# Window pooling sums its softmax on TensorE in PSUM, and memory attention signals its ramps ahead of its other constants

## The diff under test

Pooling: GpSimd's block is gone. TensorE adds the nine raised tiles by multiplying each with the identity (fp32) and accumulating over the nine in PSUM, four banks of 484 columns; behind all of those it adds in the same way, into the other four banks, the nine products that VectorE now writes into two alternating buffers of `work`. VectorE's nine additions are gone. Reciprocal and final product go in four quarters, read from PSUM, and each quarter is signalled, so that its transposes can start.

Memory attention: GpSimd makes the two ramps first and raises `made`; the memsets and selections follow, and `made` is raised a second time behind them. VectorE still waits for 1, TensorE now for 2.

```diff
--- before.py
+++ after.py
@@ -107,7 +107,7 @@
         loads, projected, copied = s.sem("loads"), s.sem("projected"), s.sem("copied")
         summed, squashed, scored, kept = s.sem("summed"), s.sem("squashed"), s.sem("scored"), s.sem("kept")
         shifted, raised, done, steps_v = s.sem("shifted"), s.sem("raised"), s.sem("done"), s.sem("steps_v")
-        totalled = s.sem("totalled")
+        weighted, totalled, added = s.sem("weighted"), s.sem("totalled"), s.sem("added")
         turned, steps_z, v_ready = s.sem("turned"), s.sem("steps_z"), s.sem("v_ready")
         block = s.block()
 
@@ -141,10 +141,26 @@
                                            work[:, w % 2, 2 * c:2 * c + 2, :], start=True, stop=True)
                 ins.then_inc(scored, 1)
 
-            pe.wait_ge(done, 1)
             pe.wait_ge(kept, WIN)
+            for w in range(WIN):
+                pe.wait_ge(raised, w + 1)
+                for c in range(4):
+                    ins = nc.tensor.matmul(proj[:, c, 0:2 * T], g.ident[:], score[:, w, 2 * c:2 * c + 2, :],
+                                           start=(w == 0), stop=(w == WIN - 1), skip_group_check=True)
+                    if w == WIN - 1:
+                        ins.then_inc(totalled, 1)
+            for w in range(WIN):
+                pe.wait_ge(weighted, w + 1)
+                for c in range(4):
+                    ins = nc.tensor.matmul(proj[:, 4 + c, 0:2 * T], g.ident[:], work[:, w % 2, 2 * c:2 * c + 2, :],
+                                           start=(w == 0), stop=(w == WIN - 1), skip_group_check=True)
+                    if c == 3 or w == WIN - 1:
+                        ins.then_inc(added, 1)
+
             for t in range(HB * 2):
                 b, half = divmod(t, 2)
+                if t % 4 == 0:
+                    pe.wait_ge(done, t // 4 + 1)
                 ins = nc.tensor.transpose(proj[0:TP, t // 4, P * (t % 4):P * (t % 4) + P],
                                           num[:, b, TP * half:TP * half + TP], g.ident[:])
                 if t % 4 == 3:
@@ -201,25 +217,18 @@
                     st.then(nc.vector.tensor_tensor(top[:], score[:, 0] if w == 3 else top[:], score[:, w - 2], ALU.max))
             for w in range(WIN):
                 nc.vector.tensor_tensor(score[:, w], score[:, w], top[:], ALU.subtract).then_inc(shifted, 1)
-            dve.wait_ge(raised, 1)
-            st.then(nc.vector.tensor_tensor(num[:], score[:, 0], xT[:, :, 0:T], ALU.mult))
-            for w in range(1, WIN):
+            for w in range(WIN):
                 dve.wait_ge(raised, w + 1)
-                st.then(nc.vector.tensor_tensor(work[:, 0], score[:, w], xT[:, :, w:w + T], ALU.mult))
-                st.then(nc.vector.tensor_tensor(num[:], num[:], work[:, 0], ALU.add))
-            dve.wait_ge(totalled, WIN - 1)
-            st.then(nc.vector.reciprocal(den[:], den[:]))
-            nc.vector.tensor_tensor(num[:], num[:], den[:], ALU.mult).then_inc(done, 1)
-
-        @block.gpsimd
-        def _(pool):
-            for w in range(1, WIN):
-                pool.wait_ge(raised, w + 1)
                 if w > 1:
-                    pool.wait_ge(totalled, w - 1)
-                nc.gpsimd.tensor_tensor(den[:], score[:, 0] if w == 1 else den[:], score[:, w],
-                                        ALU.add).then_inc(totalled, 1)
-
+                    dve.wait_ge(added, w - 1)
+                nc.vector.tensor_tensor(work[:, w % 2], score[:, w], xT[:, :, w:w + T], ALU.mult).then_inc(weighted, 1)
+            for c in range(4):
+                two = slice(2 * c, 2 * c + 2)
+                dve.wait_ge(totalled, c + 1)
+                st.then(nc.vector.reciprocal(den[:, two], proj[:, c, 0:2 * T].rearrange("p (b t) -> p b t", b=2)))
+                dve.wait_ge(added, WIN - 1 + c + 1)
+                nc.vector.tensor_tensor(num[:, two], proj[:, 4 + c, 0:2 * T].rearrange("p (b t) -> p b t", b=2),
+                                        den[:, two], ALU.mult).then_inc(done, 1)
 
 
 def normalise(nc, g, name, src=None, kept=None, fetch=None):
@@ -1563,10 +1572,16 @@
         @block.gpsimd
         def _(pool):
             st = Steps(pool, steps_p)
-            for t in (pick_e, pick_d, eye, future):
-                st.done(nc.gpsimd.memset(t[:], 0.0))
             st.done(nc.gpsimd.iota(step_i[:], pattern=[[32, KEYS], [0, TOP]], base=0, channel_multiplier=0))
             st.then(nc.gpsimd.iota(ramp_i[:], pattern=[[0, TILES], [1, TOP]], base=0, channel_multiplier=0))
+            pool.sem_inc(made, 1)
+            for t in (eye, future, pick_e, pick_d):
+                st.done(nc.gpsimd.memset(t[:], 0.0))
+            st.sync()
+            st.then(nc.gpsimd.affine_select(out=eye[:], in_=eye[:], compare_op=ALU.not_equal, fill=1.0,
+                                            base=0, pattern=[[-1, TP]], channel_multiplier=1))
+            st.then(nc.gpsimd.affine_select(out=future[:], in_=future[:], compare_op=ALU.is_ge, fill=LOW,
+                                            base=0, pattern=[[-1, TP]], channel_multiplier=1))
             for part in range(3):
                 st.then(nc.gpsimd.affine_select(out=pick_e[:], in_=pick_e[:], compare_op=ALU.not_equal, fill=1.0,
                                                 base=-32 * part, pattern=[[0, 8], [-1, 32]], channel_multiplier=1))
@@ -1582,10 +1597,6 @@
                 st.then(nc.gpsimd.affine_select(out=half, in_=half, compare_op=ALU.not_equal, fill=1.0,
                                                 base=-KEYS, pattern=[[-8, 8], [-1, 8], [0, 32]],
                                                 channel_multiplier=1))
-            st.then(nc.gpsimd.affine_select(out=eye[:], in_=eye[:], compare_op=ALU.not_equal, fill=1.0,
-                                            base=0, pattern=[[-1, TP]], channel_multiplier=1))
-            st.then(nc.gpsimd.affine_select(out=future[:], in_=future[:], compare_op=ALU.is_ge, fill=LOW,
-                                            base=0, pattern=[[-1, TP]], channel_multiplier=1))
             pool.sem_inc(made, 1)
 
             def split(m, parity, st):
@@ -1780,7 +1791,7 @@
             pe.wait_ge(folded, 3)
             find_sims(0, 0, 0, m1)
             find_sims(1, 1, 0, m2)
-            pe.wait_ge(made, 1)
+            pe.wait_ge(made, 2)
             for part in range(4):
                 if part == 0:
                     pe.wait_ge(split_ready, 1)
```

## The program it belongs to

```python
WIN = 9
score = jnp.einsum('nwsu,u->nws', jnp.tanh(qry[:, :, None, :] + key + b), v)
weight = jax.nn.softmax(score, axis=2)
out = jnp.einsum('nwsc,nws->nwc', x_win, weight)
```

```python
scores, idx = jax.lax.top_k(sim, PK_TOPK)
index = (idx0[..., :, None] + idx1[..., None, :])
score = (scores[0][..., :, None] + scores[1][..., None, :])
final_scores, pk_idx = jax.lax.top_k(score, FINAL_TOPK)
k = jnp.einsum('bnhk,bnhkd->bnhd', kv_scores, keys_table[ind])
```

## The kernel as it stood

| | us |
|---|---|
| median of 3 runs (lowest to highest) | 6556.88 (6551.8 to 6565.74) |
| the profiled execution: its own time, its span | 6571.17, 6569.3 |
| busy: PE, DVE, ACT, POOL | 5304.2, 4933.2, 2425.6, 1037.3 |
| mean granted TensorE clock, share of full speed | 0.851 |
| pooling, first subtraction to VectorE's last product | 71.36 to 174.6 |
| pooling, last copy out | about 179.1 |
| memory attention, first instructions of its block | 1906.4 |

### Its profile

One profiled execution on the slowest core, in us unless ns is written; L12 is line 12 of the kernel. 1 busy time (PEld: TensorE's weight loads), 2 busy tenths in 40 slices (PEclk: granted clock), 3 DMA queues, 4 the chain that ended last, 5 costly groups with the idle time before them and its releaser, 6 DMA issues. The chain is left out here.

```text
span 6569.3 us, 109379 instructions
## 1 busy us (share of the span) xinstructions
PE 5304.2 (81%) x32505; PEld 3071.1 (47%) x32505; DVE 4933.2 (75%) x13563; ACT 2425.6 (37%) x5684; POOL 1037.3 (16%) x1046
## 2 busy tenths in 40 slices
PE   2465663344559999999999999999999888877868
PEld 1222233222344444444444444444444488866767
DVE  8698998655658888888888888888888544456643
ACT  3323210000215555455454554545555322232333
POOL 2000000487111112111111121111111100002000
PEclk6588885567759999999999999999999855588979
DMA  0000000000001121211212211121111000000000
GB/s 7 2 0 0 0 16 3 3 4 5 3 25 45 43 67 42 55 45 53 55 42 56 55 42 55 43 60 49 45 54 53 21 5 5 4 6 5 0 12 6
DMA packets 202382, 179.08 MB, mean 27 GB/s; under 512 B 45490, under 2 KB 195956, under 8 KB 201460
## 3 DMA queue, kind: packets, MB, share of 16 engines
q1 hardware_dynamic: 192628, 170.53, 9.6%
q0 software_dynamic: 9216, 2.08, 0.5%
HBM read 147.30 MB, written 25.22 MB: 26 GB/s over the span
## 5 line engine op out<-in xcount | busy, mean ns | idle before, releaser
L1643 PE MATMUL me_kv<-me_weight,me_table 128*128 128x484 f32 x4096 | 2076.0, 588 | 0.0
L1914 DVE SCALAR_TENSOR_TENSOR me_weight<-me_d_bank,me_raw 128x484 f32<-128x484 f32 x2048 | 1344.9, 657 | 433.5 <-PE me_d_bank L1634 177.1
L1814 ACT ACTIVATE me_raw<-me_e_bank 128x484 f32<-128x484 f32 x2048 | 1172.5, 573 | 1176.6 <-PE me_e_bank L1626 1149.2
L1643 PEld LDWEIGHTS me_kv<-me_weight,me_table 128*128 128x128 f32 x4096 | 705.1, 190 | 232.2 <-ACT me_kvT L1847 42.1
L1626 PE MATMUL me_e_bank<-me_mov_e,me_pick_e 120*128 120x484 bf16 x2048 | 760.4, 371 | 26.1 <-issue 11.3
L1634 PE MATMUL me_d_bank<-me_mov_d,me_pick_d 128*128 128x484 bf16 x2048 | 756.8, 370 | 0.4 <-DVE me_weight L1914 0.3
L1634 PEld LDWEIGHTS me_d_bank<-me_mov_d,me_pick_d 128*128 128x128 bf16 x2048 | 202.8, 99 | 636.5 <-issue 484.1
L1597 POOL TENSOR_TENSOR me_shift<-me_lowest,me_log_total 121x4 f32<-121x4 f32 x64 | 13.7, 214 | 2606.2 <-ACT me_log_total L1836 2606.2
L1198 PE MATMUL gw_sums<-gw_spread,gw_row_hot 128*121 128x320 f32 x576 | 200.7, 517 | 275.7 <-DVE gw_spread L1247 275.7
L1626 PEld LDWEIGHTS me_e_bank<-me_mov_e,me_pick_e 120*128 120x128 bf16 x2048 | 199.4, 97 | 476.5 <-issue 392.0
L2191 PE MATMUL rc_sum<-rc_a,rc_w 128*128 128x16 bf16 x11568 | 355.7, 174 | 65.8 <-issue 51.5
(11 more groups left out here) (636 smaller groups left out, 9108.5 us busy)
## 6 DMA issues: line engine op xcount, KB each, us to landing
me_mov_e<-me_firsts SPq DMA_DIRECT2D x512, 181.5 KB
me_mov_e<-me_seconds SPq DMA_DIRECT2D x512, 45.4 KB
me_table<-in_memory SPq DMA_DIRECT2D x32, 512.0 KB, 3.9
me_firsts<-me_staged SPq DMA_DIRECT2D x192, 60.5 KB
me_seconds<-me_staged SPq DMA_DIRECT2D x192, 60.5 KB
gw_src_rows<-src_table,gw_src_at POOLq DMA_INDIRECT x144, 2.4
gw_dst_rows<-dst_table,gw_dst_at POOLq DMA_INDIRECT x144, 2.3
gt_dst_i<-in_L_ffn_edge_index SPq DMA_DIRECT2D x1, 1024.0 KB, 5.1
```

The source lines that it names most:

```text
L1643: ins = nc.tensor.matmul(kv[:, b % 2, 0:TK], table[:, c, :], weight[:, c % 4, :], start=(c == 0), stop=(c == CHUNKS - 1))
L1814: nc.scalar.activation(raw[:, c % 4, :], e_bank[:, c % 2, 0:TK], ACT.Exp).then_inc(exped, 1)
L1914: nc.vector.scalar_tensor_tensor(out=weight[:, c % 4, :], in0=d_bank[:, c % 2, 0:TK], scalar=15.5, in1=raw[:, c % 4, :], op0=ALU.is_le, op ...
```

## Timing with the edit

Run time went down by 0.87%.

The changed kernel takes 6500.13 us (median of 4 runs, 6490.97 to 6506.5) against 6554.34 us (6545.62 to 6565.74) before: a ratio of 0.9913, 95% interval 0.9896 to 0.9931. That is 54 us faster by the medians and 45 to 68 us by the interval. The forecast was 42 us less and a time between 6502 and 6535 us; 6500 lies just under it.

The account below looks back on a forecast made before the run. The prediction took the stages as serial, with TensorE replacing VectorE as the pooling's limit. Savings of 29 us in pooling and 13 us in memory attention sum to 42 us, from 6557 to 6515 us, range 6502 to 6535.

Parts of the forecast that it names:

- The pooling, forecast 29 us: Pooling block: 26 us from VectorE's chain ending earlier, 2.5 us from transposes and copies running behind the quarters; 29 us saved.
- VectorE's subtractions from 43.3 us to about 20: Pooling: with GpSimd silent, the nine VectorE subtractions cost about 20 us instead of 43.31.
- the new limit: Pooling: TensorE limits, 18 tiles at 3.24 us cost 58.3 us, cold clock 3.5 us, ending about 66 us in.
- the last quarter 77 us behind the first subtraction: Pooling: four quarters of reciprocal and product take 15 us, ending about 77 us in instead of 103.3.
- Why the subtractions were slow: Pooling: the stretched subtractions are those beside GpSimd's additions; one VectorE pass over such a tile takes 2.18 us.
- nine of nearly 20: Pooling: VectorE's nine additions to the numerator, nearly 20 us, go away.
- The memory attention, forecast 13 us: Memory attention start: sort 14 us sooner, some contention takes 1 us back; 13 us saved.
- the sort 14 us sooner: Memory attention: with the ramps first, VectorE waits only for the first sims, so the sort starts 14 us sooner.
- the contention of VectorE's sort with GpSimd's constants: Memory attention: GpSimd's constants now run beside the sort; contention between the two engines takes 1 us back.
- The other half of the step: Memory attention: GpSimd idles 16.16 us ahead of its first splitting, so its constants just fit in front.
- The step that failed: Whole program: the sum held only 29 us of pooling and 13 us of memory attention, nothing for other stages.
- what the two parts save reaches the end of the program: Whole program: both parts act where stages are serial, so their 42 us should reach the program's end.

## Review

### Why the forecast was too small

**The main cause of the measured gain, and its size.** The kernel became 54 us faster (45 to 68), and the largest part is the pooling block: 149.8 us instead of 179.4, 29.6 us. The second is the start of the memory attention, 9.9 us. What remains, some 15 us, lies in stages that the change doesn't touch. The part of it that the runs show is in the recurrent stage, 20.6 us shorter in the trace, as TensorE's code ahead of the loop there is longer. The kernel before with 72 matmuls added that nobody reads, and nothing taken away, became faster by 13 us (6 to 20, ratio 0.998; 18.6 by the medians). 29.6 + 9.9 + 13 is 52.5 us; the first two are from single traces and the third from timed runs, so this is an estimate and no proof. The pooling part alone measured 49 us less (30 to 67), the attention part alone 7 us less (between 15 less and 1 more), 56 us together, so the two parts add up.

**The pooling, forecast 29 us, in its trace 29.6.** The forecast took VectorE's subtractions from 43.3 us to about 20; they take 18.86. It took TensorE as the new limit, 58 us for 18 tiles and 3.5 us for a cold clock: TensorE steps by 0.81 us for the first 6 us of its sums, up to about 81 us into the span, and by 0.41 us from there, and ends 66 us behind the first subtraction, as forecast. It put the last quarter 77 us behind the first subtraction; it is done after 76.7. The reciprocals in quarters from PSUM take 12.7 us together against 12.25 in one piece. Why the subtractions were slow was read right as well: in the old trace the three subtractions ahead of GpSimd's additions step by 2.1 us and the six beside them by 6.15, in the new one, with GpSimd silent, all step by 2.1. One count was wrong: VectorE lost eight additions of 17.4 us together, not nine of nearly 20. It doesn't enter the sum, as TensorE is the limit there. The Trainium skill, page "SBUF — State Buffer", section "Who interferes with whom", says that a VectorE instruction with two SBUF inputs contends with a GpSimd instruction that reads SBUF; the traces agree with that here.

**The memory attention, forecast 13 us, in its traces 9.9.** The forecast started the sort 14 us sooner, and it starts 14.1 us sooner. The term that was mis-sized is the contention of VectorE's sort with GpSimd's constants, put at 1 us. It is 4.2 us, and nearly all of it falls on one group: five tensor_tensor sums that take 5.01 us beside GpSimd's selections over 2048 columns instead of 0.78. Eight of the sort's max instructions, with one input each, ran beside the same selections at their old length, 1.36 us. With those selections held back behind the sort the sums took 0.78 us again, so the cause is shown; but then four later products of VectorE took 11.34 us beside them instead of 5.86, GpSimd's splitting had to wait for them, and the first turned block came at 43.6 us instead of 39.2. The other half of the step was right: GpSimd's constants still fit in front of its first splitting, with 5.43 us to spare.

**The step that failed: no term for stages that aren't touched.** The forecast held that what the two parts save reaches the end of the program, and that is borne out. But it counted nothing else: it put at nothing, without a reason, what the change would do to stages behind it. In the traces two of them moved, by 20.6 and 10.9 us. The gain was 12 us more than forecast, and TensorE's longer code alone is worth 13 us (6 to 20) in the timed runs of the kernel with 72 unread matmuls.

The recurrent stage took 526.3 us instead of 546.9. TensorE's rolled loop there jumps back eight times, and at each jump it stalls for its instructions. In the kernel before it stalled twice at a jump, 3.52 and 2.52 us with 13 matmul records between; in the changed one once, 3.49 us. Eight waits fewer are 18.7 us less, and the instruction queue moved 107 packets instead of 115. The five traced kernels with exactly 72 matmuls more ahead of this loop had 107 packets and took 525.9 to 528.6 us; the other four had 115 packets and took 540.9 to 551.1 us. The old kernel with 72 unread matmuls is among the first, so longer code on TensorE is enough, and the shorter pooling isn't needed. More code isn't always better: with 120 unread matmuls the stage took 540.9 us, with 115 packets and a second stall of only 0.76 us. That fits a loop whose place against the blocks of fetched instructions decides; the place itself was not read off. The Trainium skill, page "Runtime: NRT & Kernel Launch", section "Instruction fetch mechanics", has instructions fetched in 16 KiB blocks, with a stall when a taken branch leads outside what is held; the packets here, about 16 KB each by the queue's totals, and the stalls at the jump agree.

The projections behind the pooling took 32.4 us for their stretch instead of 43.3, because TensorE had its full clock in them: 13.22 us of matmuls at 1.00 against 24.99 us at 0.52. First the reason seemed to be that the new pooling leaves TensorE with a high clock. It isn't: with TensorE kept busy at full clock through VectorE's part of the old pooling, they still took 25.16 us. In every kernel the clock is at its lower level when the transposes ahead of the projections begin and rises during them. In four traces it rose 3.0 to 3.7 us after their start and stayed up through the projections; in five it rose 4.7 to 5.5 us after and was down again about 1 us into the projections. In a trace of the changed kernel with an extra pass, in which the transposes began 2.0 us later, it was of the second kind, and the projections cost 11.2 us more. So what decides, as far as this one run shows, is when the transposes begin against the clock's changes. But these don't keep step with the program: the clock's first fall, in instructions that all nine kernels share, lay anywhere between 24.6 and 27.1 us, while TensorE's first matmul always came at about 13.0. The old pooling got fast projections too, in the kernel with 72 unread matmuls. That the trace of the changed kernel had them and the one of before had not is therefore in part luck, and that the change makes them more frequent is not shown.

**What stays open.** Whether the 10.9 us of the projections are in the timed gain. The traces of the changed kernel give 29.6 us in the pooling, 9.9 at the start of the memory attention and 20.6 in the recurrent stage, 60.1 us; with the projections it is 71. The timed gain is 54 us (45 to 68), which holds the first sum and not the second. The kernel with 72 unread matmuls has both side effects in its trace and gained 13 us (6 to 20), less than the recurrent stage alone. As an estimate, both speak for a small share of the projections in the timed runs, but each kernel has one trace, and the profiled execution of before lies 17 us above its median. How often executions without a profiler meet the good moment for the clock was not measured, nor was the delay tried the other way round with success: the old kernel with 1.7 us added kept slow projections, but its transposes began 5.5 us before the rise and so not where the test wanted them.

### What to carry to other kernels

Sums over tiles that VectorE and GpSimd do side by side on fp32 tiles in SBUF can be cheaper on TensorE by an identity, even at 3.24 us a tile of 1936 columns, when that ends both their contention and their passes; price the part of the chain that TensorE can't overlap (here the four quarters of reciprocal and product, 15 us). When a change adds or removes instructions on an engine that later runs a rolled loop, compare the instruction queue's packets and the "issue" stalls at the loop's jump in both traces before the difference is credited to the change. And widen the range of a forecast by such a loop and by any stage that starts TensorE from its lower clock: here they were worth 20.6 and 10.9 us in a trace, each more than the 9.9 us of the smaller part of the change. A stage that is faster in one trace is no gain of the change until more executions show it.

### What was unexpected of the hardware

- At its lower clock TensorE worked almost without a gap for 24 us (23.74 of 23.80 us busy, granted 0.50) and was not given the full clock, although in the new pooling it got it within 6 us of starting (0.81 us steps until 81 us). Why it was given in one place and not in the other was not tried.

```profile
194.30:197.40 3.10, 1.66 (x10) 0.99 (x9) 1.22 (x4) 1.99 (x3) 1.44 (x1) 1.00 0.00 0
197.70:221.50 23.80, 23.74 (x30) 9.22 (x28) 0.00 (x0) 9.54 (x17) 13.25 (x4) 0.50 0.00 0
```

- A kernel got 13 us faster (6 to 20) through 72 matmuls whose results nobody reads, placed 5000 us ahead of the loop that gained.
- Five small VectorE sums of 0.16 us each, with two inputs, took 5.01 us beside GpSimd's selections, six times their length, while eight max instructions with one input kept their 1.36 us beside the same selections.
